# Grouped attention layers of a fused kernel: fill pieces, output halves, value halves and GpSimd's list rearranged

## The chip, the cores and the metric

One Trainium2 chip, one core, one launch. The metric is device microseconds of that core. All times are from runs and from one hardware profile of the chip.

## The reference, cut to what matters

A sequence `x` of 8 batches of 112 rows of 512 passes through four cross-attention layers that all look at the same context, 375 rows of 512 in each batch. Layers 0 and 1 are the grouped layers that the change touches. Each of them computes

```python
q = x @ Wq + bq; k = ctx @ Wk + bk; v = ctx @ Wv + bv
attn = softmax(q k^T / 4 + mask)
x = layernorm(attn v @ Wo + bo + x) * gamma + beta
```

with 32 query heads of width 16 and 8 key heads, so that four query heads share a key head. Layer 2 is a 16-head attention with a gate, layer 3 has two wide attentions (16 heads of 128) and a feed-forward part. Each product is made of three in a rounded format: the low part of one side by the high of the other, the reverse, and high by high, so most values exist as a high and a low part.

## The kernel before, in words

`build` runs five parts one after the other, with a barrier of all engines behind each: `prepare_context`, `gqa_attention` (both grouped layers), `gated_attention`, `wide_attention` and `feed_forward`. Only `gqa_attention` (L246 on) is touched.

It runs 16 steps (2 layers by 8 batches; step `n` is batch `n % 8`), and each step has 32 **slots**, one for each query head. Every engine has a fixed list written out by hand. The constant work of slot H (= 32 n + s) on each engine:

- TensorE (PE): `turn(H)`, three transposes of the exponentials into a T bank (L710); `score(H + 3)`, the scores of a head three slots on (L702); and, unless s is a multiple of 4, `weigh` (L723), a third of the product of a key head's four heads with the values, into bank O. Then `fill(n, s)`, extra work placed by tables.
- VectorE (DVE): `maximum(H + 2)` (L861), the low part of the transposed exponentials of H - 1 (L868), then its own `fill`.
- ScalarE (ACT): `exp(H + 1)` (L579), the high part of the transposed exponentials of H (L568), then what the slot's list adds.

PE's slot H needs VectorE's constant work of slot H - 1, which needs PE's slot H - 2, so an engine can lag a slot behind and no more without a wait.

The tables (L323 to L331) place the fill. For step n + 1, the key product is six parts at slots 9 to 14 (bank A, L735) and the value product is nine parts at slots 20 to 28 (bank E, L749). For step n - 1, the output product is 12 units (bank R, L795), the first six on the half made of key heads 0 to 3, the others on the half of key heads 4 to 7; `output_slots` puts them at 7 to 19, two in slots 8, 12 and 16. `turn_at` places transposes of `x` rows and `query_at` parts of the query product (six slots each) in some steps; `piece_at` places the splitting of weight pieces by ScalarE and VectorE, which wait for the weights to land.

A half of the output is scaled by inverse sums: VectorE takes 16 reciprocals (`invert`, slots 16 and 31), GpSimd repeats them into `spread` (`repeat`, L511), PE turns them into bank E (`spread_inv`, L783, slot 18 for half 0 and slot 2 of the next step for half 1), ScalarE copies them (`spread_out`, L628), VectorE multiplies (`scale`, L923), ScalarE and VectorE split the product (L634, L927). Then `take_output` adds `x` (L934), statistics, moments, variance and norm follow on VectorE (L938 to L950, slots 21 to 27 before), and GpSimd applies power, gamma and beta (L521 to L528).

GpSimd's list (L531 to L559) in step n: `repeat(n - 1, 1)`, the splitting of the context of step n + 1 in four pieces (L484, L486) with `split_values(n, 1)` (the last key head alone) between them, `repeat(n, 0)`, bias rows, `power`, `split_values(n + 1, 0)` (seven key heads, waits until this step's weighing of them is done), `new_row(n - 1)`. The list is taken in order, so what stands ahead of `repeat(n, 1)` delays it.

The queue of SP (L447 to L475) holds the loads and stores of a step in order: mask, context, keys out (`store_keys`, after their low part is made on VectorE), four groups of stacked queries and keys (`load_stacks`, two query and two key transfers each), and the weight loads of some steps. The scores of a step's first head, made in slot 29 of the step before, wait for group 0.

Of the kernel before, what the change touches and what calls it, by code (L numbers as in the profile page):

```python
# [243 lines left out]
def gqa_attention(nc, a, scratch_ctx, X, ident, minus_half):  # L244
# [8 lines left out]
    with ExitStack() as ctx:  # L253
# [6 lines left out]
        def sem(name):  # L260
# [54 lines left out]
         out_ready, y_made, stat_made, moment_made, var_ready, rstd_ready, normed, with_gamma, row_made) = (  # L315
             sem(n) for n in (
                 "s_ready", "max_ready", "exp_done", "pt_ready", "pt_hi", "pt_lo", "o_ready", "recip_made", "inverse", "turned_inv",
                 "spread_made", "scaled", "o_hi", "o_lo", "out_ready", "y_made", "stat_made", "moment_made", "var_ready",
# [4 lines left out]
        turn_at = {(0, 1): 4, (0, 4): 5, (0, 17): 6, (0, 20): 7, (3, 17): 8, (3, 20): 9, (4, 17): 10, (5, 17): 11,  # L323
                   (7, 17): 12, (7, 20): 13, (8, 17): 14, (9, 17): 15}
# [4 lines left out]
        piece_at |= {(9, 1 + c): (5, c) for c in range(4)}  # L329
        key_slots, value_slots = range(9, 15), range(20, 29)  # L330
        output_slots = (7, 8, 8, 10, 12, 12, 14, 16, 16, 17, 18, 19)  # L331

        def turn_bank(k):
            return (T[0], T[1], O, E)[k] if k < 4 else A
# [16 lines left out]
        def _(sp):  # L351
# [95 lines left out]
            for n in range(STEPS0):  # L447
                more = n + 1 < STEPS0
                if n == 9:
                    load_norm(1)  # L450
# [8 lines left out]
                if more:  # L459
                    store_keys(n + 1)  # L460
                    load_stacks(n + 1, 0)
                    load_stacks(n + 1, 1)
                if n == 0:
# [14 lines left out]
        def _(pool):  # L478
# [9 lines left out]
            def split_values(n, last):  # L488

                pool.wait_ge(v_taken, n + 1)  # L490
                if n >= 1:
                    pool.wait_ge(o_ready, KVH * n - 1 + last)
                else:
                    pool.wait_ge(cleared, 3)
                heads = slice(KVH - 1, KVH) if last else slice(0, KVH - 1)
# [4 lines left out]
                for t in range(3):  # L500
                    spots = v_s[:, VW * t:VW * t + KVH * P].rearrange("k (h w) -> k h w", w=P)[:, heads]
                    pool.wait_ge(v_high, 6 * n + 3 * last + t + 1)
# [31 lines left out]
            split_values(0, 0)  # L534
            for n in range(STEPS0):
                more = n + 1 < STEPS0
                if n >= 1:
                    repeat(n - 1, 1)
                if n == 0:
                    add_bo(4)  # L540
                    add_bo(5)
                for c in range(DC):
                    if c == 2:
                        split_values(n, 1)
                    if more:
                        split_context(n + 1, c)
                repeat(n, 0)
                for s in (17, 20):
                    if (n, s) in turn_at:
                        add_bo(turn_at[n, s])  # L550
                if n >= 1:
                    power(n - 1)
                if more:
                    split_values(n + 1, 0)
                if n >= 1:
                    new_row(n - 1)
# [2251 lines left out]
```

## Time and profile before

| | us |
|---|---|
| median of 3 runs (lowest to highest) | 3416.46 (3412.55 to 3420.34) |
| the profiled execution | 3420.83 |
| its span, first to last instruction | 3418.8 |
| PE busy | 3076.0 (90%) |
| VectorE busy | 1805.2 (53%) |
| ScalarE busy | 1644.9 (48%) |
| GpSimd busy | 980.1 (29%) |

Shares of the whole span mix five parts with different limits. The grouped layers' slots run from 152.8 us (first `turn`) to 912 us, the barrier behind them is at 927 us; step n + 1 begins with the first `turn` of its slot 0: step 1 at 223.5, step 4 at 360.8, step 5 at 405.4, step 9 at 591.4, step 10 at 649.2, step 15 at 872.6.

A slot's length is read from a timeline as the time from one `turn` (the row "PE L710 ... x3") to the next. In rows by stretch, the columns are the stretch, its length, busy us of PE, of PE's weight loads (PEld), VectorE, ScalarE and GpSimd, each with its count of instructions, PE's granted clock (1.00 is 2.4 GHz), the share of the DMA engines and GB/s. In timelines they are start, length, engine, line, operation, output<-inputs, shape, count, and in brackets the idle time before it and what ended it.

### The profile page before, as it was taken

To read this page: it belongs to the slowest core of one execution; us is meant where nothing else is said; L and a number is where in the kernel's file an instruction comes from. 1 tells how busy PE (TensorE), PEld (TensorE's weight loads), DVE (VectorE), ACT (ScalarE), POOL (GpSimd) and SP (SyncE) were. 2 spreads that over 40 slices of the span, in tenths; PEclk is the share of its full clock that TensorE was granted. 3 is DMA by queue.
4 is the path that set the end of the run, shared out by engine and by line. 5 is a ranking of instruction groups with operands and counts; after the bars stand their busy time and mean duration, and the time that the engine had idled before them with its cause. 6 is when DMAs were issued, how large, how long until landed. Compare 5 with 4: busy or idle time off the path is not lost. (4 is left out here: it accounts for less than half of the span.)

```text
span 3418.8 us, 50296 instructions
## 1 busy us (share of the span) xinstructions
PE 3076.0 (90%) x17668; PEld 2775.2 (81%) x17668; DVE 1805.2 (53%) x4321; ACT 1644.9 (48%) x4079; POOL 980.1 (29%) x791
## 2 busy tenths in 40 slices
PE   4579898898779998989999999988999999999699
PEld 4478787887668776879998998988898999999597
DVE  5368888778734335444554545464545444454531
ACT  2367777777633333344444444433444444444250
POOL 0123332233111111224344344331343344344200
PEclk7789999999989998999999999999999999999799
DMA  7632222221155443753444434437434344333111
GB/s 274 173 91 90 78 84 80 79 79 52 66 159 163 142 141 107 205 140 96 92 120 100 105 104 104 106 88 199 115 96 113 95 105 113 90 101 77 40 47 56
DMA packets 328579, 372.84 MB, mean 109 GB/s; under 512 B 197340, under 2 KB 248712, under 8 KB 328336
## 3 DMA queue, kind: packets, MB, share of 16 engines
q1 hardware_dynamic: 328336, 369.67, 40.0%
q8 instruction: 144, 2.36, 0.4%
q14 instruction: 99, 0.81, 0.1%
HBM read 277.54 MB, written 92.06 MB: 108 GB/s over the span
## 5 line engine op out<-in xcount | busy, mean ns | idle before, releaser
L861 DVE CUSTOM_DVE_ANT_0 gqa_probs<-gqa_S,gqa_mask 112x375 f32<-112x375 f32 x512 | 276.8, 541 | 145.0 <-PE gqa_S L702 141.3
L2332 DVE TENSOR_TENSOR wide_pc_l<-wide_C,wide_pc_h 128x448 fp32r<-128x448 f32 x256 | 159.7, 624 | 366.6 <-ACT wide_pc_h L1978 366.6
L2118 PE MATMUL wide_A<-wide_ctx_h,wide_wk_l 128*128 128x376 f32 x1024 | 348.8, 341 | 4.6 <-DVE wide_wk_l L2293 4.6
L2118 PE MATMUL wide_A<-wide_ctx_l,wide_wk_h 128*128 128x376 f32 x1024 | 345.3, 337 | 0.0
L2118 PE MATMUL wide_A<-wide_ctx_h,wide_wk_h 128*128 128x376 f32 x1024 | 344.6, 337 | 0.0
L2306 DVE SCALAR_TENSOR_TENSOR wide_k_l<-wide_A,wide_vecs,wide_k_h 128x375 fp32r<-128x375 f32 x256 | 155.4, 607 | 334.9 <-ACT wide_k_h L1947 334.8
L710 PEld LDWEIGHTS gqa_T<-ident,gqa_probs 112*125 112x125 f32 x1536 | 235.6, 195 | 103.2 <-ACT gqa_probs L579 66.7
L579 ACT ACTIVATE gqa_probs<-gqa_probs,gqa_neg_max 112x375 f32<-112x375 f32 x512 | 309.7, 605 | 18.1 <-DVE gqa_neg_max L861 18.1
L710 PE MATMUL gqa_T<-ident,gqa_probs 112*125 112x112 f32 x1536 | 268.4, 285 | 55.4 <-ACT gqa_probs L579 37.2
L2104 PE MATMUL wide_C<-wide_pt_h,wide_nat_l 125*128 125x448 f32 x768 | 286.6, 373 | 29.6 <-DVE wide_pc_l L2332 27.0
L568 ACT ACTIVATE gqa_pt_h<-gqa_T 125x336 fp32r<-125x336 f32 x512 | 230.7, 451 | 156.1 <-PE gqa_T L710 154.3
L1947 ACT ACTIVATE wide_k_h<-wide_A,wide_vecs 128x375 fp32r<-128x375 f32 x256 | 146.9, 574 | 312.7 <-PE wide_A L2118 310.5
L1890 POOL CAST wide_ctx_h<-wide_ctx_raw 128x1504 fp32r<-128x1504 f32 x64 | 92.3, 1443 | 675.2 <-PE wide_A L2118 675.2
L2104 PE MATMUL wide_C<-wide_pt_h,wide_nat_h 125*128 125x448 f32 x768 | 283.9, 370 | 0.0
L2104 PE MATMUL wide_C<-wide_pt_l,wide_nat_h 125*128 125x448 f32 x768 | 281.7, 367 | 0.0
L1962 ACT ACTIVATE wide_probs<-wide_S,wide_neg_max 112x376 f32<-112x376 f32 x256 | 146.3, 572 | 277.6 <-DVE wide_neg_max L2317 275.1
L868 DVE TENSOR_TENSOR gqa_pt_l<-gqa_T,gqa_pt_h 125x336 fp32r<-125x336 f32 x512 | 256.3, 501 | 0.9 <-ACT gqa_pt_h L568 0.8
L1900 POOL TENSOR_TENSOR wide_nat_l<-wide_nat_raw,wide_nat_h 125x1536 fp32r<-125x1536 f32 x64 | 230.9, 3607 | 5.1
L702 PE MATMUL gqa_S<-gqa_k_s,gqa_q_s 128*112 128x376 f32 x512 | 213.4, 417 | 10.8 <-DMA gqa_k_s<-gqa_keys 10.4
L1892 POOL TENSOR_TENSOR wide_ctx_l<-wide_ctx_raw,wide_ctx_h 128x1504 fp32r<-128x1504 f32 x64 | 221.2, 3457 | 5.1
L1898 POOL CAST wide_nat_h<-wide_nat_raw 125x1536 fp32r<-125x1536 f32 x64 | 94.8, 1481 | 441.7 <-PE wide_C L2104 429.9
L1967 ACT ACTIVATE wide_probs<-wide_probs,wide_inv_sum 112x376 f32<-112x376 f32 x256 | 154.9, 605 | 132.5 <-DVE wide_inv_sum L2322 132.5
(382 smaller groups left out, 8137.3 us busy)
## 6 DMA issues: line engine op xcount, KB each, us to landing
wide_ctx_raw<-ctx_transposed SPq DMA_DIRECT2D x64, 752.0 KB, 5.2
wide_nat_raw<-in_ctx SPq DMA_DIRECT2D x64, 750.0 KB
wide_q<-wide_queries SPq DMA_DIRECT2D x64, 448.0 KB, 13.4
mha_k_s<-mha_keys SPq DMA_DIRECT2D x96, 188.0 KB, 3.1
wide_queries<-wide_pt_h SPq DMA_DIRECT2D x64, 224.0 KB, 2.9
wide_queries<-wide_pt_l SPq DMA_DIRECT2D x64, 224.0 KB, 3.5
wide_o<-wide_appended SPq DMA_DIRECT2D x64, 224.0 KB, 6.7
gqa_ctx_raw<-ctx_transposed SPq DMA_DIRECT2D x16, 752.0 KB, 4.5
```

The costliest lines, as they stand in the source:

```text
L568: act.activation(pt_h[:, Q % 2, :, j * L:(j + 1) * L], T[H % 2][0:KT, 0:3 * L].rearrange("k (c l) -> k c l", c=3), ACT.Copy).then_inc(pt_h ...
L579: act.activation(p, p, ACT.Exp, bias=neg_max[:, h:h + 1], scale=-1.0, accum_out=row_sum[:, h:h + 1]).then_inc(exp_done, 1)
L702: pe.matmul(Sb[H % 2][0:L, 0:KEYS], q_s[:, kv // 2, kv % 2, g, :], k_s[:, kv // 2, :], start=True, stop=True)\
L710: last = pe.transpose(T[H % 2][0:KT, c * L:(c + 1) * L], probs[:, H % PROBS, c * KT:(c + 1) * KT], ident[0:L, 0:L])
L861: vec.tensor_tensor_reduce(probs[:, H % PROBS, :], Sb[H % 2][0:L, 0:S], mask[:, n % 2, :], -1.0, FLT_MAX, ALU.add, ALU.min, neg_max[:, h:h ...
L868: vec.tensor_tensor(pt_l[:, Q % 2, :, cols], T[H % 2][0:KT, 0:3 * L].rearrange("k (c l) -> k c l", c=3), pt_h[:, Q % 2, :, cols], ALU.subt ...
L1892: pool.tensor_tensor(ctx_l[:], ctx_raw[:], ctx_h[:], ALU.subtract).then_inc(ctx_lo, 1)
L1900: pool.tensor_tensor(nat_l[:], nat_raw[:], nat_h[:], ALU.subtract).then_inc(nat_lo, 1)
L2104: last = pe.matmul(out, l, r, start=k == 0, stop=k == len(terms) - 1)
L2118: last = pe.matmul(A[t % 2][:, 0:KEYS], l[:, c, cols], r[:, c, :], start=c == 0 and k == 0, stop=c == DC - 1 and k == 2)
L2306: vec.scalar_tensor_tensor(k_l[:, t, 0:S], A[t % 2][:, 0:S], vecs[:, n // LAYER, c:c + 1], k_h[:, t, 0:S], ALU.add, ALU.subtract).then_inc ...
L2332: vec.tensor_tensor(w_pc_l[:, c, :, cols], C[c % 2][:, 0:4 * L].rearrange("p (j l) -> p j l", j=4), w_pc_h[:, c, :, cols], ALU.subtract).t ...
```

## The change

Nothing is computed in another way; work is moved, and two banks and one semaphore (`half_read`) change roles.

- PE's tables: output units at slots 3 to 8 (half 0) and 25 to 30 (half 1), one in each slot; value parts at 15 to 24 without 18; key parts stay at 9 to 14. In the last step output of the step before stands at 3 to 14 and half 0 of its own at 25 to 30. Row transposes move to slots 2, 5, 8, 11 or 20.
- Half 0's inverse sums are turned into bank A in place of E, early rows into E in place of A.
- VectorE: `key` at slot 17 (was 16), `take_values` at 26 (29), `take_output` at 31 (21), statistics, moments, variance and norm of step n - 2 at 0, 1, 1 and 9 (of n - 1 at 23, 25, 25, 27).
- Values are split four key heads and four, in place of seven and one.
- GpSimd's order in step n: `repeat(n - 1, 1)`, `power(n - 2)`, context pieces 2 and 3 of n + 1, `split_values(n, 1)`, `new_row(n - 2)`, early bias rows, `repeat(n, 0)`, the late bias row, `split_values(n + 1, 0)`, context pieces 0 and 1 of n + 2.
- SP: gamma and beta of layer 1 are loaded behind the first two stack groups of step 9; the last weight piece of layer 1 is split at slots 10, 12, 14 and 16 of step 9 (was 1 to 4).

```diff
...
-turn_at = {(0, 1): 4, (0, 4): 5, (0, 17): 6, (0, 20): 7, (3, 17): 8, (3, 20): 9, (4, 17): 10, (5, 17): 11,
-           (7, 17): 12, (7, 20): 13, (8, 17): 14, (9, 17): 15}
+turn_at = {(0, 2): 4, (0, 5): 5, (0, 8): 6, (0, 11): 7, (3, 20): 8, (4, 20): 9, (5, 5): 10, (5, 20): 11,
+           (7, 20): 12, (8, 20): 13, (9, 5): 14, (9, 20): 15}
...
 piece_at |= {(3, 8 + 2 * c): (3, c) for c in range(4)} | {(8, 22 + c): (4, c) for c in range(4)}
-piece_at |= {(9, 1 + c): (5, c) for c in range(4)}
-key_slots, value_slots = range(9, 15), range(20, 29)
-output_slots = (7, 8, 8, 10, 12, 12, 14, 16, 16, 17, 18, 19)
+piece_at |= {(9, 10 + 2 * c): (5, c) for c in range(4)}
+late_rows = [k for (n, s), k in turn_at.items() if s == 20]
+key_slots, value_slots = range(9, 15), (15, 16, 17, 19, 20, 21, 22, 23, 24)
+output_slots = (3, 4, 5, 6, 7, 8, 25, 26, 27, 28, 29, 30)
...
 def turn_bank(k):
-    return (T[0], T[1], O, E)[k] if k < 4 else A
+    return (T[0], T[1], O, E)[k] if k < 4 else A if k in late_rows else E
...
     for n in range(STEPS0):
         more = n + 1 < STEPS0
-        if n == 9:
-            load_norm(1)
         if more:
...
             load_stacks(n + 1, 1)
+        if n == 9:
+            load_norm(1)
         if n == 0:
...
-    def split_values(n, last):
+    def split_values(n, half):
...
         if n >= 1:
-            pool.wait_ge(o_ready, KVH * n - 1 + last)
+            pool.wait_ge(o_ready, KVH * (n - 1) + 4 * half + 4)
         else:
             pool.wait_ge(cleared, 3)
-        heads = slice(KVH - 1, KVH) if last else slice(0, KVH - 1)
+        heads = slice(4 * half, 4 * half + 4)
         raw = v_raw[:].rearrange("k t (h d) -> k t h d", d=16)[:, :, heads]
...
             spots = v_s[:, VW * t:VW * t + KVH * P].rearrange("k (h w) -> k h w", w=P)[:, heads]
-            pool.wait_ge(v_high, 6 * n + 3 * last + t + 1)
+            pool.wait_ge(v_high, 6 * n + 3 * half + t + 1)
             pool.tensor_tensor(spots[:, :, 16:32], raw[:, t], spots[:, :, 0:16], ALU.subtract).then_inc(v_made, 1)
...
     def repeat(n, half):
...
     split_values(0, 0)
+    split_context(1, 0)
+    split_context(1, 1)
     for n in range(STEPS0):
-        more = n + 1 < STEPS0
         if n >= 1:
             repeat(n - 1, 1)
-        if n == 0:
-            add_bo(4)
-            add_bo(5)
-        for c in range(DC):
-            if c == 2:
-                split_values(n, 1)
-            if more:
-                split_context(n + 1, c)
-        repeat(n, 0)
-        for s in (17, 20):
+        if n >= 2:
+            power(n - 2)
+        if n + 1 < STEPS0:
+            split_context(n + 1, 2)
+            split_context(n + 1, 3)
+        split_values(n, 1)
+        if n >= 2:
+            new_row(n - 2)
+        for s in (2, 5, 8, 11, 20):
+            if s == 20:
+                repeat(n, 0)
             if (n, s) in turn_at:
                 add_bo(turn_at[n, s])
-        if n >= 1:
+        if n + 1 < STEPS0:
+            split_values(n + 1, 0)
+        else:
             power(n - 1)
-        if more:
-            split_values(n + 1, 0)
-        if n >= 1:
             new_row(n - 1)
-    repeat(STEPS0 - 1, 1)
-    power(STEPS0 - 1)
-    new_row(STEPS0 - 1)
+        if n + 2 < STEPS0:
+            split_context(n + 2, 0)
+            split_context(n + 2, 1)
+    n = STEPS0 - 1
+    repeat(n, 1)
+    power(n)
+    new_row(n)
...
 def _(act):
...
             if i:
-                act.wait_ge(out_ready, B)
+                act.wait_ge((half_read, out_ready)[kind - 1], B)
             act.activation(wo_h[:, kind - 1, c], stage[:, c], ACT.Copy).then_inc(st_hi, 1)
...
     def spread_out(n, half):
...
             act.wait_ge(o_lo, 2 * n + half)
-        act.activation(o[:], E[:, 0:4 * L], ACT.Copy).then_inc(spread_made, 1)
+        act.activation(o[:], (A, E)[half][:, 0:4 * L], ACT.Copy).then_inc(spread_made, 1)
...
     def output(n, half):
         act.wait_ge(scaled, 2 * n + half + 1)
-        if n >= 1 and half == 0:
-            act.wait_ge(out_ready, n)
+        if n >= 1:
+            act.wait_ge(out_ready if half else half_read, n)
         act.activation(o_h[:, half, :], o[:], ACT.Copy).then_inc(o_hi, 1)
...
             pe.wait_ge(pt_lo, 4 * Q + 4)
-            if kv == 0 or kv == KVH - 1:
+            if kv % 4 == 0:
                 pe.wait_ge(v_made, 6 * n + (6 if kv else 3))
-            if kv % 4 == 0 and Q:
-                pe.wait_ge(scaled, Q // 4)
+                if Q:
+                    pe.wait_ge(scaled, Q // 4)
         for p in (pt_l, pt_h):
...
     def turn_rows(k):
         if k >= 4:
-            take("A", h_lo, k + 1)
+            take("A" if k in late_rows else "E", h_lo, k + 1)
         if k >= 8:
...
     def spread_inv(n, half):
-        take("E", spread_made, 2 * n + half + 1)
+        to = (A, E)[half]
+        take("AE"[half], spread_made, 2 * n + half + 1)
         pe.wait_ge(inverse, 2 * n + half + 1)
         for g in range(4):
-            last = pe.transpose(E[:, g * L:(g + 1) * L], inv_sum[:, g].rearrange("l p r -> l (p r)"), ident[0:L, 0:L])
+            last = pe.transpose(to[:, g * L:(g + 1) * L], inv_sum[:, g].rearrange("l p r -> l (p r)"), ident[0:L, 0:L])
         last.then_inc(turned_inv, 1)
...
     def output(n, unit):
...
                              start=unit == 0 and g == 0, stop=unit == 11 and g == 3)
-        if unit == 11:
-            last.then_inc(out_ready, 1)
+        if unit == 5 or unit == 11:
+            last.then_inc(half_read if unit == 5 else out_ready, 1)
...
     def fill(n, s):
...
             keys(n + 1, s - key_slots[0])
-        if more and s in value_slots:
-            values(n + 1, s - value_slots[0])
+        if more:
+            for part in range(9):
+                if value_slots[part] == s:
+                    values(n + 1, part)
         if n >= 1:
             for unit in range(12):
-                if output_slots[unit] == s:
+                if (output_slots[unit] if more else unit + 3) == s:
                     output(n - 1, unit)
+        if not more and 25 <= s < 31:
+            output(n, s - 25)
...
     spread_inv(STEPS0 - 1, 1)
-    for unit in range(12):
+    for unit in range(6, 12):
         output(STEPS0 - 1, unit)
...
             split_kv(1, 1)
+        if s == 17 and more:
+            key(n + 1)
         if s == 16:
-            if more:
-                key(n + 1)
             invert(n, 0)
...
             low_output(n, 0)
-        if s == 29 and more:
+        if s == 26 and more:
             take_values(n + 1)
...
                 low_output(n - 1, 1)
-            elif s == 21:
+            elif s == (31 if more else 15):
                 take_output(n - 1)
-            elif s == 23:
+        if n >= 2:
+            if s == 0:
+                statistics(n - 2)
+            elif s == 1:
+                moments(n - 2)
+                variance(n - 2)
+            elif s == 9:
+                norm(n - 2)
+        if not more:
+            if s == 18:
                 statistics(n - 1)
-            elif s == 25:
+            elif s == 19:
                 moments(n - 1)
                 variance(n - 1)
-            elif s == 27:
+            elif s == 25:
                 norm(n - 1)
...
```

## Rows read from the trace of the kernel before

**Rows 1.** Busy time by stretch: steps 1 to 14, step 4, step 9, the end.

```profile
223.50:872.60 649.10, 593.92 (x3750) 534.98 (x3750) 519.04 (x1575) 496.91 (x1449) 193.29 (x356) 0.97 0.26 78
...
360.80:405.40 44.60, 40.18 (x261) 35.55 (x261) 36.33 (x111) 34.74 (x104) 14.47 (x26) 1.00 0.33 87
...
591.40:649.20 57.80, 45.93 (x274) 41.22 (x273) 39.79 (x116) 37.77 (x110) 15.25 (x28) 0.85 0.33 76
...
872.60:926.00 53.40, 42.04 (x240) 33.64 (x239) 36.86 (x111) 33.86 (x101) 12.75 (x23) 0.99 0.02 7
```

**Rows 2.** Waits of 152 to 912 us: releaser, total, times, longest.

```profile
ACT gqa_wo_h L622 <- DMA gqa_stage<-in_L_xattn_Wo: 33.7, 3, 14.1
...
PE gqa_E L783 <- POOL gqa_spread L511: 30.2, 14, 2.4
```

**Rows 3.** Timeline, all engines, where step 4 passes into step 5.

```profile
405.09 0.24 DVE L918 RECIPROCAL gqa_recip<-gqa_row_sum 112x16 f32<-112x16 f32 x1
...
405.71 0.72 POOL L499 CAST gqa_v_s<-gqa_v_raw 125x112 fp32r<-125x112 f32 x3 [6.98 <-PE gqa_O L723]
...
407.41 0.48 PE L710 MATMUL gqa_T<-ident,gqa_probs 112*125 112x112 f32 x3
...
407.55 1.29 POOL L526 TENSOR_TENSOR gqa_y<-gqa_y,gqa_gamma 112x512 f32<-112x512 f32 x1
...
410.12 0.61 POOL L511 COPY gqa_spread<-gqa_recip 112x512 f32<-112x512 f32 x1
...
410.68 0.50 POOL L484 CAST gqa_ctx_h<-gqa_ctx_raw 128x376 fp32r<-128x376 f32 x1
...
410.88 0.57 PE L783 MATMUL gqa_E<-ident,gqa_spread 112*128 112x112 f32 x4 [2.40 <-POOL gqa_spread L511]
...
411.26 0.99 POOL L486 TENSOR_TENSOR gqa_ctx_l<-gqa_ctx_raw,gqa_ctx_h 128x376 fp32r<-128x376 f32 x1
...
411.29 0.49 PE L710 MATMUL gqa_T<-ident,gqa_probs 112*125 112x112 f32 x3
```

**Rows 4.** Timeline of PE in step 5: starts of slots 14 to 24.

```profile
426.43 0.48 PE L710 MATMUL gqa_T<-ident,gqa_probs 112*125 112x112 f32 x3
...
428.13 0.48 PE L710 MATMUL gqa_T<-ident,gqa_probs 112*125 112x112 f32 x3
...
429.04 0.48 PE L710 MATMUL gqa_T<-ident,gqa_probs 112*125 112x112 f32 x3
...
432.21 0.48 PE L710 MATMUL gqa_T<-ident,gqa_probs 112*125 112x112 f32 x3
...
433.97 0.48 PE L710 MATMUL gqa_T<-ident,gqa_probs 112*125 112x112 f32 x3
...
435.33 0.48 PE L710 MATMUL gqa_T<-ident,gqa_probs 112*125 112x112 f32 x3
...
436.21 0.53 PE L710 MATMUL gqa_T<-ident,gqa_probs 112*125 112x112 f32 x3
...
437.54 0.53 PE L710 MATMUL gqa_T<-ident,gqa_probs 112*125 112x112 f32 x3
...
438.88 0.53 PE L710 MATMUL gqa_T<-ident,gqa_probs 112*125 112x112 f32 x3
...
440.62 0.53 PE L710 MATMUL gqa_T<-ident,gqa_probs 112*125 112x112 f32 x3
```

**Rows 5.** Lines of VectorE: count, ns min/median/max, first and last start.

```profile
L934 DVE TENSOR_TENSOR gqa_y<-gqa_R,X x16: 676/677/692, 254.8 to 920.9; 112x512 f32<-112x512 f32 x16
...
L938 DVE BATCH_NORM_STATS2 gqa_stats<-gqa_y x16: 679/680/695, 257.7 to 921.6; 112x6 f32<-112x512 f32 x16
```

**Rows 6.** Timeline of the DMA queue in step 4: keys out, last stack of group 0.

```profile
385.87 0.35 SPq L408 DMA_DIRECT2D gqa_keys<-gqa_k_h  x1
...
391.05 0.68 SPq L424 DMA_DIRECT2D gqa_k_s<-gqa_keys  x1
```

**Rows 7.** The scores' line (L702): what ended PE's idle time before it, us, times.

```profile
  DMA gqa_k_s<-gqa_keys: 20.9, 2
```

More of the change, by code:

```diff
@@ L314, in gqa_attention @@
         (s_ready, max_ready, exp_done, pt_ready, pt_hi, pt_lo, o_ready, recip_made, inverse, turned_inv, spread_made, scaled, o_hi, o_lo,
-         out_ready, y_made, stat_made, moment_made, var_ready, rstd_ready, normed, with_gamma, row_made) = (
+         half_read, out_ready, y_made, stat_made, moment_made, var_ready, rstd_ready, normed, with_gamma, row_made) = (
              sem(n) for n in (
                  "s_ready", "max_ready", "exp_done", "pt_ready", "pt_hi", "pt_lo", "o_ready", "recip_made", "inverse", "turned_inv",
-                 "spread_made", "scaled", "o_hi", "o_lo", "out_ready", "y_made", "stat_made", "moment_made", "var_ready",
+                 "spread_made", "scaled", "o_hi", "o_lo", "half_read", "out_ready", "y_made", "stat_made", "moment_made", "var_ready",
                  "rstd_ready", "normed", "with_gamma", "row_made"))
-        turn_at = {(0, 1): 4, (0, 4): 5, (0, 17): 6, (0, 20): 7, (3, 17): 8, (3, 20): 9, (4, 17): 10, (5, 17): 11,
-                   (7, 17): 12, (7, 20): 13, (8, 17): 14, (9, 17): 15}
+        turn_at = {(0, 2): 4, (0, 5): 5, (0, 8): 6, (0, 11): 7, (3, 20): 8, (4, 20): 9, (5, 5): 10, (5, 20): 11,
+                   (7, 20): 12, (8, 20): 13, (9, 5): 14, (9, 20): 15}
         query_at = {(0, 23): 4, (1, 1): 5, (1, 23): 6, (2, 1): 7, (5, 23): 8, (6, 1): 9, (6, 23): 10, (7, 1): 11,
```

## The prediction

> **What bounds the kernel now.** I read the busy time by stretch first, then the list of waits, then the timeline at a step's border, then PE's timeline inside a step, because the change only touches the grouped layers' slots. Steps 1 to 14 take 649.1 us of the span, and PE is busy for 593.9 of them by modelled ends; step 4, a step without query parts, takes 44.6 at a granted clock of 1.00 [rows 1].
>
> The price of each piece of fill comes from PE's timeline in step 5, as differences of `turn` starts [rows 4]. Slot 15 holds the constant work with a weighing and nothing else: 429.04 - 428.13 = 0.91. Slot 19 adds an output unit: 1.36, so a unit costs 0.45. Slot 14 adds a key part to that: 1.70, so 0.34. Slot 21 holds a weighing and a value part: 1.33, so 0.42. Slot 18 holds weighing, output and the turned inverse sums: 1.76, so 0.40. Slot 23 adds a query part to a value slot: 1.74 - 1.33 = 0.41. Slot 20 has a value part and no weighing: 0.88, so constant work without weighing is 0.46. The pieces add up, so in these slots PE is the limit; where PE needs less, I take 0.90 as the floor of a slot, between the two shortest of these (0.88 and 0.91), since VectorE and ScalarE have constant work of their own.
>
> PE's own need in a step is then 24 x 0.91 + 8 x 0.46 + 12 x 0.45 + 6 x 0.34 + 9 x 0.42 + 2 x 0.40 = 37.5. With 66 query parts and 8 row transposes (priced as the inverse sums, also four transposes) the 14 steps need 525.4 + 27.1 + 3.2 = 555.7. So 93 of the 649.1 are waits and slots under the floor. Two waits can be named:
> - **Inverse sums of half 1.** The reciprocal starts at 405.09, but GpSimd is then at the seven key heads of the values (it had waited for PE's weighing), goes on with two operations for the new row from 407.55, and repeats the sums only at 410.12; PE waits in slot 2 and turns them at 410.88 [rows 3]. The slot lasts 411.29 - 407.41 = 3.88 where 1.31 would do: 2.57 lost. The list of waits has this wait 14 times [rows 2]: 36 us.
> - **Step 9** takes 57.8, 13.2 more than step 4, at a clock of 0.85 [rows 1]. Its query parts and rows explain 3.3 of that. ScalarE waits three times for pieces of Wo, 33.7 in all [rows 2]; one of the three is here. About 10.
>
> The other 47 are slots with two pieces next to slots with none, the wait for half 1's split in slot 7, and VectorE's fill in thin slots.
>
> **The change part by part.**
>
> *PE's tables.* The same pieces, spread so that no slot has two. Slots with a weighing: 2 plain x 0.91, 9 with output x 1.36, 5 with a key part x 1.25, 6 with a value part x 1.33, 2 with inverse sums x 1.31: 30.9. The eight without weighing carry at most one piece and stay at the floor, 8 x 0.90 = 7.2. Together 38.1.
>
> *GpSimd's list.* The repeat of half 1 now stands first in a step. Ahead of it, since slot 26, are half of the values (seven heads took from 405.71 to 407.55, so four take between 1.0 and 1.84; I take 1.5) and two context pieces of 0.50 + 0.99 [rows 3]: 4.5. From slot 27 to the end of the step PE needs 5.9, so GpSimd is free about when the reciprocal comes, and slot 2's turn is another 2.7 us on, of which the repeat takes 0.61. The spare is 3 us or so: the 2.57 go. `power` now stands ahead of two context pieces and waits for the variance of slot 1; behind it are one small operation and 3.0 of context, done by slot 5 or 6, and the keys need that in slot 9. Half 1 of the values, wanted in slot 21, and the new row, wanted in slot 31, have more room still. Nothing on GpSimd's list is then late; its busy time of 14.5 in step 4 [rows 1] is unchanged.
>
> *Output halves.* Half 0 in slots 3 to 8 was ready in slot 22 of the step before, half 1 in slots 25 to 30 since slot 6: slot 7's wait goes. It is counted above.
>
> *VectorE's moves.* This is what the change adds: the reciprocal (0.24), the sum with `x` (0.68), the statistics (0.68) and two small operations (0.24 each at most, as the reciprocal) now lie in slots 31, 0 and 1 [rows 3, 5], where PE has no piece to hide them: 2.08. Behind them are VectorE's own maxima and low parts, and PE waits for those. Slot 2's inverse sums cover 0.4, and after six output slots VectorE stands about half a slot ahead: I take 1.2, between 0 and 2.08. `key` one slot later delays the keys' store, see the rivals; PE's turn into bank A in slot 18 needs it done, which is due just then: 0, at most 0.6 in a step.
>
> A step is then 38.1 + 1.2 = 39.3 in place of 44.6.
>
> *The sum.* 14 x 39.3 = 550.2; queries 27.1; rows 3.2; in six steps query parts lie in slots 1 and 2 and fill the wait just counted, 6 x 0.82 = 4.9 less. For what no row prices (ScalarE's and VectorE's weight pieces in steps 3, 8 and 9, the low clock behind step 0, low parts made while GpSimd reads) I add 4, between 0 and 15. That gives 579.6 for the stretch of 649.1: **69.5 less**. Step 9's late piece now has until slot 10, nine slots or some 11 us later than now, which is about the mean of the three waits: a microsecond or two of it may stay. Step 0 is held by the other two waits for Wo [rows 2], whose loads stay where they are in the queue: 0, between -5 and +3. The end (53.4, [rows 1]) has six units fewer behind the last slot, but they ran beside the chain of inverse sums; against that VectorE's fill now lies in thin slots: 0, between -3 and +3.
>
> The profiled execution took 3420.8; the sum against it gives 3351.3. It lies 4.4 above the median of the runs shown, so against the median I predict 3347.
>
> *A rule that would give another sum.* In step 4 PE is busy 40.2 of 44.6 but its weight loads only 35.6, and VectorE 36.3 [rows 1]; I took the slots' additive prices, 37.5, as PE's need. The Trainium skill ("Perfetto Trace Analysis", Identifying the Most-Contended Engine) says that busy time of matmuls is a bad measure of PE's headroom, and that the share of weight loads should be used. By that, PE would not be the limit at 37.5, and an evened-out step could fall to VectorE's 36.3. The additive differences speak against it here.
>
> **The rivals.**
> - *Only the named waits go.* If evening out the pieces gains nothing, because the thin slots' time returns elsewhere (VectorE's border work, a chain from the inverse sums to slot 5), the gain is 36 + 10 = 46: 3370. For it: 2.08 of VectorE's work moves into thin slots. Against: additive prices.
> - *The repeat is still late.* The change would not do what it says: if the values' split starts over 3 us later than slot 27, or a context lands late, GpSimd reaches the repeat too late and slot 2 waits again, up to 36: 3383. For it: the list ahead of it is 4.5 long with a spare of 3.
> - *VectorE's share as the limit*, as in the section on the rule: steps of 36.3 in place of 39.3, 42 less: 3305.
> - *Slower: the stacked keys.* The keys' low part comes a slot later, and the slots from 18 to 28 shrink to 13.4. Today the first key store goes out at 385.87 and the last stack of group 0 is issued by 391.73, 5.9 us [rows 6]; about 7 are left for landing. PE's next scores wait if it takes longer, and the step is slower than today if landing takes over 7 + 5.3 = 12.4 us in most steps; at 14 us the kernel takes 3416 + 14 x 1.7 = 3440. Against: the scores waited for this load only twice, 20.9 in all [rows 7].
> - *No change*: several small waits at once eat the gain: 3416.
>
> **How the numbers follow.** The forecast has 0.66, only the named waits 0.12, the late repeat 0.08, VectorE's share 0.04, slower 0.05, no change 0.05. A measurement of this kernel can tell about 0.2% (6.8 us) from no change; the first four cases are faster by more. The forecast's own ends come from its terms: all lower ends (border work 0 for 1.2, allowance 0, step 0 and end -8) give 29 less, 3318; all upper ends (2.08, 0.6 for bank A, allowance 15, +6) give 38 more, 3385. They won't all meet at one side; 3322 to 3385 holds the forecast and the first two rivals, about 8 in 10.
>
> **What would show it.** Right: quiet steps of 39 to 40 us; slot 2 near 1.3 with GpSimd's repeat starting within 1 us of the reciprocal; slots 3 to 8 and 25 to 30 at 1.36 and 0.9; step 9 below 45 and its clock at 1.00; the only regular waits of PE at slots 0 to 2, on VectorE. Wrong: waits of PE on GpSimd's repeat or on the stacked keys at each border, waits on VectorE in the value slots, or a clock below 0.95 in quiet steps.

## The result and the profile after

| | before | after |
|---|---|---|
| median of 3 runs, us | 3416.46 | 3360.22 (3358.97 to 3364.52) |
| ratio, 95% interval | | 0.9833 (0.9806 to 0.9859) |
| the profiled execution, us | 3420.83 | 3358.97 |
| its span, us | 3418.8 | 3357.2 |
| steps 1 to 14, us | 649.1 | 586.2 |
| step 0, us | 70.7 | 68.9 |
| the rest of the span, us | 2699.0 | 2702.1 |

The change makes the kernel 1.7% faster: 56.2 us by the medians, 61.9 by the two profiled executions. The forecast was 3347, and the range of 3322 to 3385 holds the result. All of the gain lies in the slots of steps 0 to 14; the 152.8 us ahead of them are the same, and what follows them is 3.1 longer.

Busy time by stretch of the changed kernel (columns as in [rows 1]): steps 1 to 14, step 4 and step 9.

```profile
221.70:807.90 586.20, 570.64 (x3750) 526.00 (x3749) 511.87 (x1569) 495.87 (x1449) 186.73 (x352) 1.00 0.28 87
...
349.40:389.10 39.70, 38.77 (x261) 35.99 (x260) 35.58 (x111) 34.56 (x103) 14.24 (x27) 1.00 0.37 102
...
559.80:604.20 44.40, 42.80 (x278) 38.60 (x277) 38.89 (x117) 37.30 (x110) 15.79 (x28) 1.00 0.45 98
```

Against [rows 1], step 4 is down from 44.60 to 39.70 with nearly the same PE instructions, and PE's idle time in the 14 steps from 55.2 to 15.6 (586.20 - 570.64). Step 9 has fallen from 57.80 at a clock of 0.85 to 44.40 at 1.00.

The list of waits of the changed kernel for the slots (releaser, total, times, longest), the rows that answer to [rows 2]:

```profile
ACT gqa_wo_h L628 <- DMA gqa_stage<-in_L_xattn_Wo: 22.7, 3, 11.3
...
PE gqa_T L716 <- DVE gqa_pt_l L879: 16.8, 33, 1.3
```

PE's wait for GpSimd's repeated inverse sums is gone from the list altogether. What PE waits for in the steps now is above all VectorE's low part, 16.8 in 33 places; its longer waits for ScalarE's exponentials are the two long slots of step 0. ScalarE still waits three times for Wo, 11.0 less in all.

The timeline of all engines where step 4 passes into step 5, as in [rows 3]:

```profile
388.57 0.24 DVE L929 RECIPROCAL gqa_recip<-gqa_row_sum 112x16 f32<-112x16 f32 x1
...
388.73 0.63 DVE L945 TENSOR_TENSOR gqa_y<-gqa_R,X 112x512 f32<-112x512 f32 x1
...
388.87 0.61 POOL L512 COPY gqa_spread<-gqa_recip 112x512 f32<-112x512 f32 x1 [1.63 <-DVE gqa_recip L929]
...
389.14 0.48 PE L716 MATMUL gqa_T<-ident,gqa_probs 112*125 112x112 f32 x3
...
390.15 0.68 DVE L949 BATCH_NORM_STATS2 gqa_stats<-gqa_y 112x6 f32<-112x512 f32 x1
...
390.38 0.55 PE L716 MATMUL gqa_T<-ident,gqa_probs 112*125 112x112 f32 x3 [0.58 <-DVE gqa_pt_l L879]
...
391.86 0.55 PE L716 MATMUL gqa_T<-ident,gqa_probs 112*125 112x112 f32 x3 [0.34 <-DVE gqa_pt_l L879]
...
392.83 0.55 PE L790 MATMUL gqa_E<-ident,gqa_spread 112*128 112x112 f32 x4
...
393.21 0.49 PE L716 MATMUL gqa_T<-ident,gqa_probs 112*125 112x112 f32 x3
```

VectorE's reciprocal starts at 388.57 and GpSimd, which had been waiting for it for 1.63, repeats at 388.87; done at 389.48, it is 3.35 ahead of PE's turn at 392.83. Slot 2 lasts 393.21 - 391.86 = 1.35, where [rows 3] had 3.88. The price stands just above it: the sum with `x` (L945) and the statistics (L949) now lie between VectorE's constant work, and `turn` waits 0.58 and 0.34 for the low part, so slots 0 and 1 last 1.24 and 1.48.

PE's timeline in step 4, starts of slots 3 to 5, of 12 and 13, of 28 and 29, to be read as [rows 4]:

```profile
353.48 0.49 PE L716 MATMUL gqa_T<-ident,gqa_probs 112*125 112x112 f32 x3
...
354.86 0.48 PE L716 MATMUL gqa_T<-ident,gqa_probs 112*125 112x112 f32 x3
...
355.81 0.48 PE L716 MATMUL gqa_T<-ident,gqa_probs 112*125 112x112 f32 x3
...
364.62 0.48 PE L716 MATMUL gqa_T<-ident,gqa_probs 112*125 112x112 f32 x3
...
365.45 0.48 PE L716 MATMUL gqa_T<-ident,gqa_probs 112*125 112x112 f32 x3
...
384.55 0.48 PE L716 MATMUL gqa_T<-ident,gqa_probs 112*125 112x112 f32 x3
...
385.51 0.48 PE L716 MATMUL gqa_T<-ident,gqa_probs 112*125 112x112 f32 x3
```

An output unit beside a weighing makes a slot of 1.38 (slot 3), one without a weighing 0.95 and 0.96 (slots 4 and 28). Slot 12, a key part and no weighing, takes 0.83, which is under the floor of 0.90 that the prediction put under every slot.

The DMA queue of the changed kernel in step 4, first key store and last stack of group 0 as in [rows 6], and from the scores' line the row that answers to [rows 7]:

```profile
371.61 0.35 SPq L409 DMA_DIRECT2D gqa_keys<-gqa_k_h  x1
...
376.81 0.68 SPq L425 DMA_DIRECT2D gqa_k_s<-gqa_keys  x1
```

```profile
  DMA gqa_k_s<-gqa_keys: 20.6, 2
```

The last stack of group 0 is issued 5.2 us behind the first key store, as in [rows 6] by the same reading, and the scores wait for it no more often than before: both waits stand ahead of the first slot, so in the slots PE never waits for it.

### The profile page after: what moved, and what is told of

It reads as the page before. It is cut to its first block and busy times, and to the rows that moved or that the text cites. A ratio compares the mean times of both kernels' runs of the same rounds, so it can differ in the third digit from the quotient of the medians.

```text
span 3357.2 us, 50295 instructions
## 1 busy us (share of the span) xinstructions
PE 3058.0 (91%) x17668; PEld 2773.6 (83%) x17668; DVE 1803.3 (54%) x4321; ACT 1644.7 (49%) x4079; POOL 978.2 (29%) x791
## 5 line engine op out<-in xcount | busy, mean ns | idle before, releaser
L716 PE MATMUL gqa_T<-ident,gqa_probs 112*125 112x112 f32 x1536 | 260.6, 279 | 41.2 <-ACT gqa_probs L585 24.0
```

The lines of the kernel that those rows point to most:

```text
L716: last = pe.transpose(T[H % 2][0:KT, c * L:(c + 1) * L], probs[:, H % PROBS, c * KT:(c + 1) * KT], ident[0:L, 0:L])
```

## The experiments

All edits are made to the changed kernel unless it is said that they are made to the one before. Each ratio is taken against runs of the kernel before made beside that experiment: their median was 3416.46 for the changed kernel, 3422.95 for e1 to e4 and 3421.64 for e5 to e8. The whole time moves by some us from run to run for reasons outside the slots: span less steps 1 to 14 lies between 2764 and 2777 in all these profiles but the last. So each verdict is read from the stretch of steps 1 to 14, and from step 13, a quiet step with no query part, no row and no weight piece.

| kernel | median, us | ratio to before (95%) | steps 1 to 14 | step 13 |
|---|---|---|---|---|
| before | 3416.46 | | 649.1 | 44.22 |
| changed | 3360.22 | 0.9833 (0.9806 to 0.9859) | 586.2 | 39.36 |
| e1, repeat and row first | 3389.85 | 0.9913 (0.9887 to 0.9939) | 620.8 | 42.15 |
| e7, repeat first, row late | 3386.03 | 0.9895 (0.9874 to 0.9917) | 615.3 | 41.32 |
| e2, Wo's pieces early | 3370.71 | 0.9847 (0.9825 to 0.9869) | 598.4 | 39.36 |
| e3, output slots of before | 3394.63 | 0.9915 (0.9892 to 0.9937) | 615.2 | 42.20 |
| e4, VectorE's border work moved | 3355.39 | 0.9808 (0.9785 to 0.9831) | 579.7 | 38.58 |
| e5, repeat behind two pieces | 3355.24 | 0.9811 (0.9784 to 0.9837) | 587.0 | 39.36 |
| e6, three units twice | 3375.67 | 0.9867 (0.9846 to 0.9889) | 604.8 | 40.74 |
| e8, e4 and weight pieces moved | 3330.18 | 0.9742 (0.9721 to 0.9764) | 574.0 | 38.60 |

The theory is the prediction's: in a quiet step PE's pieces add up, and what the change wins is the wait for the inverse sums, the wait for Wo in step 9 and the evening-out, less what VectorE's moved work costs. The two banks that change roles and the halving of the values were not tried alone. The rivals are those on record: only the named waits count; the repeat is just in time and no earlier; PE's need is that of its weight loads.

### e1 and e7: the repeat alone, in the kernel before

```diff
         if n >= 1:
             repeat(n - 1, 1)
+            split_values(n, 0)
+        if n >= 2:
+            new_row(n - 2)
...
-        if more:
-            split_values(n + 1, 0)
-        if n >= 1:
-            new_row(n - 1)
```

e7 is the same with `new_row(n - 2)` behind the four context pieces.

> The kernel before, with one thing of the change alone: GpSimd repeats half 1's inverse sums ahead of the seven heads' values and of the new row. If the wait in slot 2 costs what the sum took, 14 times 2.57 = 36 us go: about 3380, quiet steps of 42 us in place of 44.6. Rival: the wait only moves to slots 4 to 7 (the chain of copy, scale and low part is next) and under 15 us go: over 3401.

> The kernel before with half 1's repeat first, and the new row behind the context pieces too. In the first trial the repeat in front brought 28 us in steps 1 to 14 in place of 36, and slot 9 grew from 1.25 to 1.9, where PE begins the keys. If that is because the context pieces now stand behind the new row on GpSimd, slot 9 falls back to 1.25 and the 14 steps take 649 - 36 = 613, the kernel about 3380. Rival: slot 9 waits for something else (ScalarE, the bank), and the stretch stays at 621, the kernel at 3390.

e1 takes 28.3 from steps 1 to 14, not 36. The wait in slot 2 is gone (1.30 in step 13), but another came. GpSimd's timeline of e1 at the border of steps 4 and 5, and PE's around slot 9:

```profile
395.43 0.61 POOL L511 COPY gqa_spread<-gqa_recip 112x512 f32<-112x512 f32 x1 [6.68 <-DVE gqa_recip L918]
...
397.83 1.30 POOL L526 TENSOR_TENSOR gqa_y<-gqa_y,gqa_gamma 112x512 f32<-112x512 f32 x1
...
406.93 1.00 POOL L486 TENSOR_TENSOR gqa_ctx_l<-gqa_ctx_raw,gqa_ctx_h 128x376 fp32r<-128x376 f32 x1
```

```profile
406.54 0.48 PE L710 MATMUL gqa_T<-ident,gqa_probs 112*125 112x112 f32 x3
...
408.03 0.60 PE L735 MATMUL gqa_A<-gqa_ctx_h,gqa_wk_l 128*128 128x376 f32 x2 [0.42 <-issue]
...
408.46 0.48 PE L710 MATMUL gqa_T<-ident,gqa_probs 112*125 112x112 f32 x3
```

The repeat is at the front, but the two operations of the new row (2.6 from 397.83 on) stand ahead of the four context pieces, the last of which ends at 407.93, and PE's first key part starts 0.10 behind it: slot 9 lasts 408.46 - 406.54 = 1.92 where 1.25 would do. The profile calls that wait "issue", so its releaser is read from the two timelines, and e7 tests it: with the row behind the context pieces slot 9 is back at 1.23.

```profile
406.42 0.48 PE L710 MATMUL gqa_T<-ident,gqa_probs 112*125 112x112 f32 x3
...
407.65 0.48 PE L710 MATMUL gqa_T<-ident,gqa_probs 112*125 112x112 f32 x3
```

e7 takes 33.8 from the stretch. That is what the order of GpSimd's list is worth by itself, where the prediction had 36. Two of the 14 steps gave nothing: step 1 (46.17 to 46.32), in which PE had no such wait before either, and step 9 (57.78 to 57.61), where Wo holds PE in slot 2 anyway. So the gain is 12 times 2.8, not 14 times 2.57: the 14 waits of [rows 2] are those of steps 2 to 15, and the last lies outside the stretch. The changed kernel avoids e1's trap too: it makes two context pieces in the step before and the row behind the other two.

### e2: Wo's last piece back at slots 1 to 4 of step 9

```diff
-piece_at |= {(9, 10 + 2 * c): (5, c) for c in range(4)}
+piece_at |= {(9, 1 + c): (5, c) for c in range(4)}
```

> The changed kernel with the last weight piece of layer 1 split at slots 1 to 4 of step 9 again. If the wait for its landing is the other named wait, step 9 grows by 8 to 11 us (from 44.4 to 53 or more) and the kernel takes about 3369. Rival: in the changed kernel the landing comes early enough (its transfers no longer share the queue with gamma and beta), and nothing changes: 3360.

Step 9 of e2 by stretch, its row in the list of waits between 500 and 700 us, and PE's timeline at slots 2 and 3:

```profile
560.90:617.30 56.40, 43.62 (x277) 40.18 (x276) 39.03 (x117) 37.55 (x109) 15.75 (x28) 0.88 0.34 77
```

```profile
ACT gqa_wo_h L628 <- DMA gqa_stage<-in_L_xattn_Wo: 12.6, 1, 12.6
```

```profile
563.62 0.55 PE L716 MATMUL gqa_T<-ident,gqa_probs 112*125 112x112 f32 x3 [0.32 <-DVE gqa_pt_l L879]
...
577.03 0.97 PE L716 MATMUL gqa_T<-ident,gqa_probs 112*125 112x112 f32 x3 [11.89 <-ACT gqa_probs L585]
...
577.67 0.64 PE L708 MATMUL gqa_S<-gqa_k_s,gqa_q_s 128*112 128x376 f32 x1
```

Steps 1 to 14 are 12.2 longer, and step 9 alone is 12.0 longer (56.4 for 44.4): ScalarE waits 12.6 for the piece, its exponentials stand behind that, and PE's slot 2 lasts 13.41. The clock is part of it: the transposes behind the wait take 0.97 where those ahead of it take 0.55, slot 3 lasts 2.68 for 1.38. So the price of step 9's wait was 12, a little over the prediction's "about 10" and over the 8 to 11 expected here; the rival, by which the piece lands early enough, is out.

### e3: the output units back at the slots of before

```diff
-output_slots = (3, 4, 5, 6, 7, 8, 25, 26, 27, 28, 29, 30)
+output_slots = (7, 8, 8, 10, 12, 12, 14, 16, 16, 17, 18, 19)
```

With Wo's last piece at slots 8 to 11 of step 9, since the second half's units then stand at slots 14 to 19 and need it earlier.

> The changed kernel with the output units in the slots of before (two in slots 8, 12 and 16, none from 25 to 30); the last weight piece is split at slots 8 to 11 of step 9, since the units ask for it earlier. If evening out the pieces is worth something, quiet steps grow from 39.4 to 42 or 43 (thin slots 25 to 31 stay at 0.9, VectorE's work there is no longer covered, slot 7 may wait for half 1): 40 us more, about 3400. Rival, only the named waits count: within 5 us of 3360.

Steps 1 to 14 of e3 by stretch, and PE's starts of slots 16 to 18 of step 4:

```profile
224.20:839.40 615.20, 586.83 (x3750) 520.99 (x3748) 514.28 (x1569) 498.48 (x1449) 186.38 (x351) 1.00 0.27 83
```

```profile
376.44 0.53 PE L716 MATMUL gqa_T<-ident,gqa_probs 112*125 112x112 f32 x3
...
378.35 0.48 PE L716 MATMUL gqa_T<-ident,gqa_probs 112*125 112x112 f32 x3
...
380.16 0.48 PE L716 MATMUL gqa_T<-ident,gqa_probs 112*125 112x112 f32 x3
```

Slots 16 and 17 take 1.91 and 1.81, while slots 25, 26 and 30, where the units had been, last 1.04, 0.97 and 0.97. The stretch is 29.0 longer, the quiet step 2.84. It isn't 40 in all because a step whose thin slots hold query parts loses less: step 6 has 45.00 for 43.95. Step 9 is the exception, 49.06 for 44.38. Its earlier pieces wait for Wo again, as the list of e3's waits between 500 and 700 us shows, and slot 9 lasts 3.97:

```profile
ACT gqa_wo_h L628 <- DMA gqa_stage<-in_L_xattn_Wo: 3.1, 1, 3.1
```

Step 9 lies 4.6 above step 5, which has the same pieces without Wo's (49.06 for 44.45); in the changed kernel it lies 1.8 above (44.38 for 42.55). So some 2.8 of the 29.0 are this wait and not the units. e3 is also not the layout of before, since its value parts stay at 15 to 24 and fill slots 16, 17 and 19 further. e7 and the changed kernel, in which no value part stands beside an output unit, say the same: from the one to the other the quiet step falls from 41.32 to 39.36, although VectorE's border work, 0.78 by e4, is added. So a good part of the gain is the evening-out, and the rival by which only the named waits count is out.

### e4: VectorE's work taken off the border

```diff
-                    elif s == (31 if more else 15):
+                    elif not more and s == 17:
                         take_output(n - 1)
                 if n >= 2:
-                    if s == 0:
+                    if s == 2:
+                        take_output(n - 2)
+                    elif s == 7:
                         statistics(n - 2)
-                    elif s == 1:
+                    elif s == 9:
                         moments(n - 2)
                         variance(n - 2)
-                    elif s == 9:
+                    elif s == 13:
                         norm(n - 2)
```

`power(n - 2)` goes behind `split_values(n, 1)` on GpSimd.

> The changed kernel with VectorE's sum with x moved from slot 31 to slot 2 of the next step, statistics from 0 to 7, moments and variance from 1 to 9, norm from 9 to 13, and GpSimd's power behind the values. If VectorE's border work is what makes slots 0 and 1 longer (1.24 and 1.48 for 0.90 and 0.91), they fall back to 0.90 and 0.91, quiet steps to 38.4, 13 us less: about 3347. Rival: these slots are long for another reason (ScalarE's constant work in slots without a piece), and nothing changes: 3360; or the sum with x at slot 2 delays the output's first unit in slot 3 and the time grows.

PE's timeline of e4 from slot 31 of step 4 to slot 3 of step 5:

```profile
387.83 0.48 PE L715 MATMUL gqa_T<-ident,gqa_probs 112*125 112x112 f32 x3
...
388.72 0.48 PE L715 MATMUL gqa_T<-ident,gqa_probs 112*125 112x112 f32 x3
...
389.75 0.55 PE L715 MATMUL gqa_T<-ident,gqa_probs 112*125 112x112 f32 x3 [0.37 <-DVE gqa_pt_l L878]
...
390.72 0.48 PE L715 MATMUL gqa_T<-ident,gqa_probs 112*125 112x112 f32 x3
...
392.01 0.49 PE L715 MATMUL gqa_T<-ident,gqa_probs 112*125 112x112 f32 x3
```

Slots 0, 1 and 2 now last 1.03, 0.97 and 1.29 where the changed kernel has 1.24, 1.48 and 1.35; what is left is a wait of 0.37 in slot 0, which lasts 1.02 in the kernel before too; its cause was not separated. The quiet step falls by 0.78, so VectorE's moved work was indeed the cost there. In the whole stretch only 6.5 of the hoped-for 13 come: where query parts lie in slots 1 and 2 the gain is about 0.5 a step, step 1 has none of the moved work at its border and gains nothing, and step 9 gives 1.36 back, because it comes earlier and its weight piece doesn't (ScalarE waits 1.9 for it, in the changed kernel 0.98; slot 11 lasts 2.87 for 1.97). By the whole time e4 can't be told from the changed kernel, the intervals overlap.

### e5: two context pieces ahead of the repeat

```diff
+            if n + 1 < STEPS0:
+                split_context(n + 1, 2)
+                split_context(n + 1, 3)
             if n >= 1:
                 repeat(n - 1, 1)
             if n >= 2:
                 power(n - 2)
-            if n + 1 < STEPS0:
-                split_context(n + 1, 2)
-                split_context(n + 1, 3)
```

> The changed kernel with half 1's repeat behind two context pieces in GpSimd's list, so that it starts some 2.5 us later. If GpSimd has the spare of about 3 us that the working took, slot 2 loses at most half a microsecond a step: 3360 to 3367. Rival, the spare is smaller than 1 us: slot 2 waits 2 us and more in each step, 28 us or more, and the kernel takes 3388 or longer.

GpSimd's row and PE's row at the same border:

```profile
388.88 0.61 POOL L512 COPY gqa_spread<-gqa_recip 112x512 f32<-112x512 f32 x1
```

```profile
391.50 0.55 PE L790 MATMUL gqa_E<-ident,gqa_spread 112*128 112x112 f32 x4
```

No cost: the quiet step is 39.36 and PE turns the sums with no wait before it. (The 0.8 by which the stretch is longer lies in step 9, 45.43 for 44.38.) The repeat ends at 389.49, 2.0 ahead of the turn, where it is 3.35 ahead in the changed kernel. So it comes 1.35 later and not 2.5: the rest of the two pieces filled GpSimd's wait of 1.63 for the reciprocal. The change's order is not on a knife's edge, and the repeat need not stand at the very front; it must not stand behind the values and the new row as well.

### e6: three output units made twice

```diff
 if (output_slots[unit] if more else unit + 3) == s:
     output(n - 1, unit)
+    if unit in (6, 7, 8):
+        output(n - 1, unit)
```

> The changed kernel with three of the twelve output units (6, 7 and 8, in slots 25 to 27) done twice. If PE's pieces add up at the prices of its timeline, 45 units at 0.45 make it 20 us longer, 3380, and slots 25 to 27 grow from 1.37 and 1.42 to 1.82 and 1.87. If PE's limit is its weight loads, a unit costs its two loads, 0.35: 16 us, 3376. If VectorE is the limit of a step, the units hide: under 5 us, 3360 to 3365. (The doubled units add their products twice to the output.)

PE's starts of slots 26, 27 and 28 of step 4 in e6:

```profile
386.39 0.48 PE L716 MATMUL gqa_T<-ident,gqa_probs 112*125 112x112 f32 x3
...
388.20 0.48 PE L716 MATMUL gqa_T<-ident,gqa_probs 112*125 112x112 f32 x3
...
390.04 0.48 PE L716 MATMUL gqa_T<-ident,gqa_probs 112*125 112x112 f32 x3
```

The slots grow from 1.42, 1.37 and 1.36 to 1.88, 1.82 and 1.83, and steps 1 to 14 by 18.6 for 42 units, 0.443 each. That is the prediction's additive 0.45. The weight loads of a unit take 0.35 (two of 0.175), which would make 14.7, and work hidden under VectorE would have cost nothing.

### e8: e4 with the weight pieces moved

```diff
-piece_at = {(0, 7 + c): (1, c) for c in range(4)} | {(0, 28 + c): (2, c) for c in range(4)}
-piece_at |= {(3, 8 + 2 * c): (3, c) for c in range(4)} | {(8, 22 + c): (4, c) for c in range(4)}
-piece_at |= {(9, 10 + 2 * c): (5, c) for c in range(4)}
+piece_at = {(0, (22, 23, 25, 27)[c]): (1, c) for c in range(4)} | {(1, (11, 13, 18, 23)[c]): (2, c) for c in range(4)}
+piece_at |= {(3, (11, 23, 25, 29)[c]): (3, c) for c in range(4)} | {(8, (18, 23, 25, 27)[c]): (4, c) for c in range(4)}
+piece_at |= {(9, (11, 13, 18, 23)[c]): (5, c) for c in range(4)}
...
-    load_wo(0, 0)
...
         if n + 2 < STEPS0:
             load_context(n + 2)
+        if n == 0:
+            load_wo(0, 0)
```

> The fourth trial (VectorE's border work moved) with two more moves: all weight pieces are split in slots in which PE has a piece of its own (11 to 29), and Wo of layer 0 is loaded behind the contexts of steps 1 and 2 and split at slots 22 to 27 of step 0 and 11 to 23 of step 1, since its products are wanted only in step 1. If the two long slots of step 0 (12.7 and 11.7) are waits for Wo alone, they go and step 0 takes 47 to 50 us in place of 69; steps 3, 8 and 9 lose some 4 us together: about 3330. Rival: the context's landing holds slot 9 instead, or the queue blocks on Wo and the stacks come late: step 0 and 1 together stay within 5 us, about 3351.

Steps 0 and 1 to 14 of e8 by stretch, then GpSimd's and the DMA queue's timeline in step 0:

```profile
153.60:205.70 52.10, 42.24 (x251) 38.20 (x251) 36.82 (x111) 37.27 (x110) 17.34 (x29) 0.84 0.42 109
205.70:779.70 574.00, 567.39 (x3748) 525.59 (x3749) 513.87 (x1571) 495.52 (x1452) 187.33 (x352) 1.00 0.31 91
```

```profile
168.31 0.50 POOL L486 CAST gqa_ctx_h<-gqa_ctx_raw 128x376 fp32r<-128x376 f32 x1 [25.13 <-DMA gqa_ctx_raw<-ctx_transposed]
```

```profile
156.05 0.44 SPq L391 DMA_DIRECT2D gqa_ctx_raw<-ctx_transposed  x1
```

This version beats both kernels: 30.0 under the changed one by medians, with an interval (0.9721 to 0.9764) that lies clear of its 0.9806 to 0.9859. Step 0 falls from 68.9 to 52.1, because ScalarE no longer stands there waiting for Wo. Steps 3, 8 and 9 fall from e4's 41.79, 40.25 and 45.75 to 40.56, 39.21 and 42.95. What step 0 still waits for is the context of step 1: issued at 156.05 behind the eight stack transfers, it lets GpSimd start only at 168.31, 25.13 after it was free, and slot 9 of that step lasts 10.14. That is the rival's condition in part, and why step 0 missed the expected 47 to 50; steps 3, 8 and 9 gave 5.1 for the expected 4.

## Why the prediction was right, and where it was off

**The three sources.** Each taken alone, the repeat is worth 33.8 (e7, in the kernel before; predicted 36), Wo's pieces 12.2 (e2, predicted about 10) and the output's slots 26.2 (e3's 29.0 less 2.8 for Wo; a part of the predicted "other 47"). They add to 72.2, the change brings 62.9 in this stretch. VectorE's border work accounts for the 9.3 between in size: moving it off brought 6.5 (e4), and by the slots it is at most 12.7 (0.98 in each of the 13 steps that have it, next point). Whether the three overlap besides was not separated. That 36 came so near is in part luck, since too many waits were counted at too low a price (e7).

**The sum for steps 1 to 14**, from PE's timeline of all slots:

| term | predicted | measured |
|---|---|---|
| 14 quiet steps | 550.2 | 14 x 39.36 = 551.0 |
| query parts with their credit | 22.2 | 6 x 2.17 + 5 x 2.41 = 25.1 |
| row transposes | 3.2 | 8 x 0.40 = 3.2 |
| allowance, weight pieces above all | 4 | 2.45 + 1.14 + 1.28 + 1.77 + 0.20 = 6.8 |
| sum | 579.6 | 586.1 |

- *The quiet step* came out at 39.36 for 39.3. The border lengthened slots 0 to 3 by 0.34 + 0.56 + 0.04 + 0.04 = 0.98, predicted 1.2; PE's pieces took 38.4 for 38.1. The floor of 0.90 was no floor (slot 12 has 0.83), and slots with one unit and no weighing lie above it (0.95); the seven slots without a weighing behind slot 0 took 6.5 for 6.3. Pieces 0.3 over and a border 0.2 under nearly cancel, so agreement to 0.06 is in part luck.
- *The credit for query parts* is the term that failed. The prediction let parts in slots 1 and 2 fill the border's wait for 0.82 a step. PE's starts of slots 0 to 3 in step 2 of the changed kernel show what they did:

```profile
265.67 0.48 PE L716 MATMUL gqa_T<-ident,gqa_probs 112*125 112x112 f32 x3
...
267.05 0.55 PE L716 MATMUL gqa_T<-ident,gqa_probs 112*125 112x112 f32 x3 [0.72 <-DVE gqa_pt_l L879]
...
268.52 0.55 PE L716 MATMUL gqa_T<-ident,gqa_probs 112*125 112x112 f32 x3
...
270.31 0.48 PE L716 MATMUL gqa_T<-ident,gqa_probs 112*125 112x112 f32 x3
```

  Slot 1 stayed at 1.47, so its part filled the wait; slot 0 grew by 0.14, slot 2 by the full 0.43. Six parts cost 2.17 in place of 2.46, a credit of 0.29. In slot 2 of a quiet step PE has no wait to fill: it works through the inverse sums and goes on to the next `turn` without idling. As to slot 0, VectorE's low part of the queries (L896, 0.68) stands ahead of the reciprocal there, which starts 0.44 ahead of the slot where the quiet border has 0.57. The missing credit is 3.2 of the 6.6 by which the stretch was missed; the five groups of parts from slot 23 on came 0.3 cheaper than priced.
- *The allowance* was too small: steps 3, 7, 8, 9 and 14 lie 6.8 above the sum of their other pieces. In step 7 it is at the border again, where VectorE's weight pieces (0.68 each) stand among the moved work and slots 0 and 1 take 1.97 and 2.08. e8 shows that part of it is a matter of where the pieces stand.

**GpSimd's spare.** "3 us or so" was 3.35 behind the repeat, and e5 spent 1.35 of it at no cost. The prediction had GpSimd free about when the reciprocal comes; it was free 1.63 earlier, so the whole spare is nearer 5. The rival of the late repeat falls with that.

**Step 9** has its clock back (0.85 to 1.00) and takes 44.4, as forecast below 45.

**The rivals.** Only the named waits: out by e3. Slower by stacked keys: the last stack of group 0 is out 5.2 behind the first store, as before (the prediction's 5.9 runs to the end of that issue), and PE waits for it no more often. VectorE's share as the limit: quiet steps stop at 39.36, not 36.3, and e6's units didn't hide under VectorE. PE's need by weight loads: out by e6. No change: out by the interval of the result. The Trainium skill ("Perfetto Trace Analysis", Identifying the Most-Contended Engine) would judge headroom by the share of weight loads, beside the matmul work done as a share of the peak (MFU), and not by the matmuls' busy time. In step 4 the share of weight loads rose from 0.80 to 35.99 of 39.70 = 0.91, and e4 brought it to 36.02 of 39.00. What was left above the weight loads was not free for use: every unit added there cost its whole 0.44, so here the measured price decides against the share of weight loads; MFU was not worked out.

**The whole time.** The spans differ by 61.6, predicted 69.5. Of the missing 7.9, 6.6 are the steps above and 3.1 what follows step 14, while step 0 gave 1.8 where 0 was predicted. Of the 3.1, 0.3 is the end of the grouped layers, where 0 was predicted, and 2.8 is the parts behind them, which the change leaves alone. By medians another 5.3 is missing: mainly, the profiled execution lay 4.4 above its median before and lies 1.3 below it after. That makes the 13.2 between 3347 and 3360.2; 8.4 of it (3.1 and 5.3) is no more than runs of one kernel differ by.

## What to carry to other kernels

Where a slot's length is the sum of what one engine does in it, price each piece by differences of slots, and spread the pieces until no slot has two: the gain can be added up in advance. Before crediting a piece with filling a wait, look whether that slot has a wait; the engine may already be the limit there. In a hand-written list, an operation that another engine needs early goes ahead of those with room, and what it is moved past has to be followed to its own due time, as the new row ahead of the context pieces in e1 showed.

## What the runs showed of the hardware

The clock belongs to a wait's price: behind 11.89 us of idle PE in e2, the granted clock of the next 2.7 us is 0.50 (its lower level, 1.2 GHz), three transposes take 0.97 in place of 0.55 and a row of scores 0.64 in place of 0.41. Slots 3 and 4 of that step last 2.68 and 1.50 in place of 1.38 and 0.96, so up to 1.8 of the 12.0 are the clock's. With no such wait steps 1 to 14 run at 1.00 (0.97 before).

A context transfer, 5.9 us from issue to landing in e8's median, took 12.3 until GpSimd could use it where it was issued right behind eight stack transfers; that those held it up was not tried.
